# The patch embedding reads its input in token order, and the copies out of PSUM become flat

### Which function is being tuned?

```python
xp = jnp.pad(x, ((0, 0), (0, 0), (0, PAD), (0, 0)), mode='edge')
...
patches = xp[:, :, idx, :]
patches = jnp.transpose(patches, (0, 4, 2, 3, 1))
xf = jnp.fft.rfft(patches, axis=-2, norm='ortho')
...
x_emb = x_emb @ W.T
return x_emb.reshape(B, V * N, -1)
...
h = _L0_tok_ref(x, L0_tok_W)
h = jnp.concatenate([jnp.broadcast_to(cls_tok, (h.shape[0], 1, h.shape[2])), h], axis=1)
h = h + _L0_attn_ref(_layernorm(h, axis=-1), ...)
h = h + _L0_ffn_ref(_layernorm(h, axis=-1), ...)
```

### Which lines change?

The moving operand of the embedding's matmuls is read with the variable outside and the group `m` inside, so consecutive columns are 256 fp32 numbers (1024 bytes) apart; before, 32 consecutive columns lay side by side. The bank `A0` then holds its columns in token order (variable, patch). ScalarE's copy of `u` becomes flat on both sides. VectorE's copy of `v` goes, for each of 32 variables, from patches 1 to 15 of the bank to patches 0 to 14 of `uv`. The small matmul into `A1` and the number of instructions stay.

```diff
-        uv_v = uv[:, :].rearrange("p (v n) -> p n v", n=NPATCH)
+        uv_n = uv[:, :].rearrange("p (v n) -> p v n", n=NPATCH)
...
                     for q in range(4):
-                        last = mm(A0[:, :], wf[:, q, :, :], xt[:, :, VARS * q + UV * c:VARS * q + UV * c + UV],
+                        part = xt[:, :, VARS * q + UV * c:VARS * q + UV * c + UV].rearrange("p m v -> p v m")
+                        last = mm(A0[:, :], wf[:, q, :, :], part,
                                   start=q == 0, stop=q == 3)
...
-                    fn(uv_v[0:D, :, :], A0[0:D, :].rearrange("p (m v) -> p m v", v=UV), ACT.Copy).then_inc(u_done, 1)
+                    fn(uv[0:D, :], A0[0:D, :], ACT.Copy).then_inc(u_done, 1)
...
-                    dve.tensor_copy(uv_v[D:P, 0:15, :],
-                                    A0[D:P, UV:].rearrange("p (m v) -> p m v", v=UV)).then_inc(v_done, 1)
+                    dve.tensor_copy(uv_n[D:P, :, 0:15],
+                                    A0[D:P, :].rearrange("p (v m) -> p v m", v=UV)[:, :, 1:16]).then_inc(v_done, 1)
                     dve.wait_ge(uv_ps, 2 * u + 2)
-                    dve.tensor_copy(uv_v[D:P, 15, :], A1[D:P, 0:UV]).then_inc(v_done, 1)
+                    dve.tensor_copy(uv_n[D:P, :, 15], A1[D:P, 0:UV]).then_inc(v_done, 1)
```

### Where does the old version spend its time?

The page is one execution under the profiler, slowest core; times in us unless marked ns, Lnnn a source line. Parts: engine busy times, 40 slices in busy tenths (PEclk is TensorE's granted clock), DMA queues, the critical chain, the costliest instruction groups (busy, mean ns, idle before and its releaser), DMA issues.

```text
span 323.6 us, 4576 instructions
## 1 busy us (share of the span) xinstructions
PE 262.8 (81%) x1303; PEld 142.9 (44%) x1303; DVE 236.3 (73%) x618; ACT 124.0 (38%) x240; POOL 99.5 (31%) x100
## 2 busy tenths in 40 slices
PE   3074799489997998899989989999899888877770
PEld 3032575465554444454545445545454454333220
DVE  0045494844898889878988888789888987884644
ACT  1003221250753275318533644184336533533430
POOL 0001052100561156115611551156115511641361
PEclk9996656979999999999999989999999999999996
DMA  8960000869000997092009960920093009106600
GB/s 184 208 244 2 0 1 0 167 120 228 12 1 4 198 214 127 6 222 52 0 4 214 213 108 4 226 49 0 4 210 66 0 19 225 37 0 151 131 1 16
DMA packets 22629, 29.68 MB, mean 92 GB/s; under 512 B 5080, under 2 KB 13784, under 8 KB 22488
## 3 DMA queue, kind: packets, MB, share of 16 engines
q1 hardware_dynamic: 22616, 29.53, 43.0%
HBM read 28.21 MB, written 1.31 MB: 91 GB/s over the span
## 4 chain that ended last, share of the span: by engine, by line
DVE 35%; PE 25%; DMA 18%; issue 11%; ACT 4%; POOL 2%; SPq 1%; DVEq 1%; POOLq 0%; ACTq 0%
DMA gbs<-router_weights 11%; DVE prod L786 8%; PE A L386 7%; PE yb L475 5%; DMA xt<-in_x 5%; DVE x2s L311 4%; DVE x L311 4%; PE B L438 3%; DMA router_weights<-gT 3%; PE zb L467 2%; PE zb L468 2%; DVE gsm L765 2%; DVE st L299 2%; DVE st L288 1%; DVE xs L743 1%
## 5 line engine op out<-in xcount | busy, mean ns | idle before, releaser
L611 ACT ACTIVATE hr<-zb,par 128x512 f32<-128x512 f32 x128 | 80.8, 682 | 63.6 <-PE zb L468 63.2
L931 POOL TENSOR_TENSOR acc<-acc,prod 128x512 f32<-128x512 f32 x48 | 62.4, 1300 | 85.9 <-DVE prod L786 84.7
L475 PE MATMUL yb<-hr,w2s 128*64 128x512 f32 x256 | 72.5, 620 | 4.9 <-ACT hr L611 2.5
L467 PE MATMUL zb<-xs,w1h 128*128 128x512 f32 x128 | 57.8, 452 | 0.7 <-ACT hr L611 0.4
L305 POOL TENSOR_TENSOR st<-st,mhalf 128x4 f32<-128x4 f32 x24 | 24.5, 1020 | 102.0 <-DVE st L301 102.0
L468 PE MATMUL zb<-xs,w1l 128*128 128x512 f32 x128 | 51.3, 401 | 0.0
L786 DVE SCALAR_TENSOR_TENSOR prod<-yb,par,gbs 128x512 f32<-128x512 f32 x56 | 41.2, 747 | 5.7 <-PE yb L475 4.4
L386 PE MATMUL A<-xt,wf 128*128 128x512 f32 x64 | 32.7, 659 | 8.8 <-DMA xt<-in_x 8.8
L467 PEld LDWEIGHTS zb<-xs,w1h 128*128 128x128 f32 x128 | 24.6, 192 | 32.5 <-ACT hr L611 18.5
L475 PEld LDWEIGHTS yb<-hr,w2s 128*64 128x64 f32 x256 | 16.4, 136 | 26.4 <-issue 16.4
L468 PEld LDWEIGHTS zb<-xs,w1l 128*128 128x128 f32 x128 | 24.6, 192 | 2.8
(11 more groups left out here) (173 smaller groups left out, 355.5 us busy)
## 6 DMA issues: line engine op xcount, KB each, us to landing
gbs<-router_weights SPq DMA_DIRECT2D x32, 512.0 KB, 7.7
xt<-in_x SPq DMA_DIRECT2D x8, 1024.0 KB, 11.7
w1raw<-in_w SPq DMA_DIRECT2D x1, 1024.0 KB, 14.1
out_tokens<-fo SPq DMA_DIRECT2D x8, 128.0 KB, 6.9
cst<-in_consts SPq DMA_DIRECT2D x1, 608.0 KB, 4.1
grev<-in_time_row SPq DMA_DIRECT2D x1, 512.5 KB, 12.4
w2s<-in_w SPq DMA_DIRECT2D x1, 512.0 KB, 14.8
par<-in_small SPq DMA_DIRECT2D x1, 317.5 KB, 15.1
```

Of the source, the lines that this page charges most:

```text
L467: mm(zb[:, k, :], w1h[:, e, :], xs[:, c, :], start=True, stop=False)
L475: last = mm(yb[D * k:D * k + D, p % 2, :], w2s[:, 2 * p + k, :], hr[:, 2 * (p % 2) + k, :], start=True, stop=True)
L611: fn(hr[:, 2 * (p % 2) + k, :], zb[:, k, :], ACT.Relu, bias=b1T[:, 2 * p + k:2 * p + k + 1]).then_inc(relu_done, 1)
L931: pool.tensor_tensor(acc[:, c, :], acc[:, c, :], prod[:, p % 2, :], ALU.add).then_inc(prod_used, 1)
```

### How long did it take before?

| | |
|---|---|
| time, median of 3 (lowest, highest) | 328.53 us (325.99, 330.4) |
| time of the profiled execution | 325.45 us |
| its span | 323.6 us |
| TensorE matmuls busy | 262.8 us (81%) |
| VectorE busy | 236.3 us (73%) |
| ScalarE busy | 124.0 us (38%) |
| GpSimd busy | 99.5 us (31%) |
| chain of waits, by engine | VectorE 35%, TensorE 25%, DMA 18%, issue 11%, ScalarE 4% |
| embedding matmuls (L386) on that chain | 6.6% |
| mean granted clock of TensorE | 0.943 of full speed |

### What happened to the run time?

The kernel now needs 5.6% more time.

The changed kernel takes 345.62 us (median of 10 runs, 343.95 to 350.34) against 326.89 us for the kernel before (10 runs): slower, ratio 1.0561, 95% interval 1.0511 to 1.0612. The ratios and intervals here compare only runs within 1.5% of the fastest of their kernel, so they differ a little from the quotients of the medians. The profiled execution has a span of 343.2 us against 323.6, 19.6 us more, at a mean granted clock of 0.950 against 0.943.

A forecast was written before the change was run, and what follows sets the result against it. TensorE, VectorE and the gate-weight DMA were taken to end the waits in turn. Matmuls were to cost 18 us (2 x 4 plus 3 x 3.4), less 2.5 for the copies: about +15, so 342 us, range 325 to 350.

The forecast's parts named there:

- One embedding grows from 3.43 to about 6.9 us: Embedding matmuls: if the 1024-byte step binds TensorE's read, a column costs about 1.7 ns in place of 0.83.
- The three later embeddings of even units cost 3.4 us each: Later embeddings on the chain of waits: 3 x 3.4 us of the 18 us the matmuls were to pay.
- The three later embeddings of odd units hide behind the load of the gate weights: Three of the eight embeddings, not on the chain of waits: their longer matmuls were to add nothing.
- The two early embeddings cost 4 us each: Embeddings of the first two units, at the lower clock: 2 x 4 us of the 18 us for the matmuls.
- The copies give back 2 to 3 us: Copies into `uv`: ScalarE's shorter by 0.45 us, VectorE's by 0.34, one on the chain per unit in about five of eight.

### Why was the prediction right in direction and size, and which steps missed?

The main cause: the moving operand's columns are 1024 bytes apart, so each lies in another 16 bytes than the one before, and in every pattern where that was so a matmul took 1.72 to 1.86 us against 0.86 flat; in the embedding it is 0.86 us for an instruction of 512 columns in place of 0.43. The embedding of one unit (one of eight parts of the tokens) takes 6.88 us in place of 3.43. With this read alone, and the copies as before, the kernel took 348.19 us, ratio 1.0651 (1.0545 to 1.0756); with the new copies alone it took 327.15, ratio 1.0005 (0.9953 to 1.0058).

The forecast was 342 us in a range of 325 to 350, and 345.62 was measured. Its parts came out unequally. Units are numbered from 0, and a window is the stretch from one unit's embedding to the next:

- One embedding grows from 3.43 to about 6.9 us. Measured: 6.88. The size is in part luck. It was taken from ScalarE's and VectorE's writes with a 64-byte step, and these leave it open: the durations of the two copies give 2.04 and 2.07 ns an element (1046 / 512, 992 / 480), ScalarE's piece of the chain of waits 1.54 (0.79 us / 512), so an embedding of 6.3 to 8.5 us; the forecast took 1.7. What stands behind it was shown by a kernel that gave each matmul its own pattern: a matmul (two instructions) takes 0.86 us flat, 0.87 with neighbours read in pairs 1024 bytes apart, 0.90 with a step of 8 bytes, 1.35 with 12, 1.80 with 16 and 1.72 to 1.86 with 1008 and 1024.
- The three later embeddings of even units cost 3.4 us each. Right: their windows grew by 3.4 us each, 10.1 in all.
- The three later embeddings of odd units hide behind the load of the gate weights. This step missed. It read "not on the chain" as "has room for 3.4 us". The room was 0.95 to 1.29 us, the time that VectorE had stood idle for this load before its first multiplication. With the stepped read this multiplication comes behind attention steps that waited 3.30 us for TensorE. The odd windows grew by 2.9 and 2.0 us and the stretch behind the last odd unit's start by 2.7, 7.6 in all against a forecast of nothing. With the change in the odd units alone the kernel took 336.24 us against 327.43, 8.8 more.
- The two early embeddings cost 4 us each. This step missed too: in the profiled executions they grew by 2.0 us (5.18 to 7.20) and 1.1 us (5.74 to 6.86). It doubled durations of which a part already ran at 0.86 us an instruction. In the second unit this goes with the clock: while 0.50 of it was granted, the flat read took 3.41 us for four instructions and the stepped one 2.56 for three, 0.85 us an instruction either way. There the step costs nothing, and what it costs comes only after the clock has risen. In the first unit the flat read began at that pace too (weight loads at 18.28, 19.13 and 19.99 us) and ended at 0.43 us (20.60, 21.03, 21.46), but the granted clock stands at 1.00 there, so the cause is open. Its size is loose as well: the flat first embedding took 5.18, 6.02 and 6.39 us in three kernels' traces, the stepped one 7.20 and 7.21.
- Behind the second embedding 1.5 us came back in the changed kernel, which the forecast did not have: four transposes took 0.65 us where they had taken 1.12, an expert matmul 0.24 where it had taken 0.43, as the clock had risen there (0.50 granted from 65 to 68 us before, 1.00 from 68 to 72 us after), and VectorE's copy was 0.3 us shorter. This depends on where the low clock falls: with the stepped read alone, nothing came back (16.7 us from the second embedding's end to the third's start, 16.4 in the kernel before, 15.0 in the changed one), and eight mixing matmuls took 1.72 us there, at a granted clock of 0.54, in place of 0.98.
- The copies give back 2 to 3 us. Missed in size. They shortened as forecast (1046 to 582 ns, 992 to 660), but in an even window only 0.05 us of it reached the end, since TensorE's path through the experts and the attention's output was ready 0.05 us after the path through the copy. In the first two units, where the tokens wait for VectorE's copy, 0.3 us each came back.

The sum of the forecast's terms is 8 + 10.2 - 2.5 = 15.7 us; it was rounded to 15, and the forecast of 342 is 13.5 above the 328.5 known at the time. The profiled executions show 19.6: 10.1 for the even windows, 7.6 for the odd ones, 1.2 from the first embedding to the third with copies and clock in it, and 0.7 because the input arrived later. So 342 came near 345.62 because two errors had opposite signs: 7.6 us too little for the odd units and 4.3 too much for the early units and copies together (8 - 2.5 = 5.5 against 1.2). That these errors nearly cancelled was luck.

The clock at the second and third embeddings (PE, PEld, DVE, ACT, POOL busy us and count, PEclk the granted clock, then the DMA share and GB/s), and the instructions on the chain of waits in the stretch of low clock. Kernel before:

```profile
49.90:54.00 4.10, 4.10 (x6) 1.53 (x5) 2.18 (x6) 0.42 (x1) 1.38 (x2) 0.50 0.00 0
72.20:75.50 3.30, 3.30 (x8) 1.14 (x6) 2.29 (x3) 0.79 (x2) 0.00 (x0) 1.00 0.97 243
...
49.95 3.41 PE A L386 x4
```

and the changed kernel:

```profile
52.20:54.50 2.30, 2.30 (x4) 0.77 (x3) 1.59 (x4) 0.42 (x1) 0.00 (x0) 0.50 0.00 0
74.10:80.80 6.70, 6.70 (x8) 1.24 (x6) 2.28 (x3) 0.77 (x2) 0.00 (x0) 1.00 0.84 192
...
52.21 2.56 PE A L387 x3
```

The flat read takes 0.85 us an instruction at a granted clock of 0.50 (3.41 / 4) and 0.43 at 1.00 (3.43 / 8); the stepped read takes 0.85 (2.56 / 3) and 0.86 (6.88 / 8).

### What carries over to other kernels?

When a layout change moves a step from a copy to a matmul's moving operand, count how often the columns go on to another 16 bytes: fp32 columns read in neighbouring pairs kept the flat pace here with 1024 bytes between the pairs (0.87 us against 0.86), single ones took twice as long (1.72). A shorter copy gains only as much as its path ends later than the next one (0.05 us of 0.45 here). And an instruction that is off the chain has some room, not unlimited room: it is the time that its consumer still waits for another input (0.95 to 1.29 us here), and what a longer duration has beyond that, counts.

### What did the runs show of the hardware that was not expected?

- The cost of a step is graded: 0.90, 1.35, 1.80 us for steps of 8, 12 and 16 bytes, from 12 bytes on in proportion to how often the read goes on to another 16 bytes (384 times in 1.35 us, 512 in 1.80).
- A step of 1008 bytes was slower (1.86 us) than one of 1024 (1.72), and one of 32 bytes (1.84) slower than one of 16 (1.80); no run here tells why.
- The stepped read took 0.85 us an instruction at a granted clock of 0.50 and 0.86 at 1.00. It was the flat read that lost when the granted clock was low (0.85 against 0.43).
